# One-hot products in place of scatters for the last expert's rows, and a row-number matrix marked by GpSimd

## The chip, the cores and the metric

One core of a Trainium2 chip runs the whole program. The metric is the device time of one execution in microseconds, as a median over several runs. In this text PE is TensorE, DVE is VectorE, ACT is ScalarE, POOL is GpSimd and SP is the engine that only issues transfers (SyncE). Each engine works through its own queue in order; queues meet only at semaphores.

## What is computed

```python
# x: 2 x 512 tokens of 128 numbers
x = x + L0_ffn(L0_cond(x, ...))     # attention, then 8 experts of three layers, 2 per token
x = x + L1_ffn(L1_cond(x, cond))    # a projection per batch, then the part below

def L1_ffn(xt):                     # n = 1024 tokens, E = 8 experts, k = 2 choices
    cap = 320                       # 1.25 * n * k / E rows per expert
    top_logits, top_idx = top_k(xt @ gate_w, 2)
    probs = softmax over the two chosen
    rank = running count of the tokens that chose an expert, first choices first
    # a choice with rank >= cap is dropped
    exp_batches[e, rank] = xt[token]
    h = gelu(exp_batches[e] @ c_fc[e] + fc_bias[e])
    exp_out = h @ c_proj[e] + proj_bias[e]
    out[token] = sum over both choices of probs * exp_out[e, rank]
```

## The kernel before

The change lies in the second half's expert layer (from about 305 us on). Its 8 experts have 320 slots each, 2,560 in all; counted through, they make 20 chunks of 128 slots (CHUNKS), five to a pair of experts (PER_PAIR). An even expert has two whole chunks and the first 64 slots (LAST) of the pair's third one; the odd expert has the other 64 slots of that chunk and two whole ones. CT is 3. The first four experts (EARLY) get their rows from tokens that lie in SBUF, the other four from a copy in DRAM.

**The head.** PE multiplies tokens by the gate, and DVE picks the two experts of each token and its rank in each (L1788 to L1814). Then DVE's queue holds: eight marks for expert 0 (`mark(0)`, L1856: compare the slot numbers 1 to 320 with a token's slot, which gives a 128x320 one-hot matrix); two instructions for the low halves of the tokens (L1896, signal `xc_lo`); eight marks for expert 1; `split_slot_numbers` (L1819 to L1837): nine small instructions that split each choice's slot number into a chunk and a place in it, 16 marks of 128x128 (`within16`, L1832: which place), and two instructions for `chunk16` (which chunk, times the token's number). `row_numbers` (L1844 to L1848) follows when PE has multiplied the two.

PE's queue in the same stretch: `gather(0)`, eight products with the tokens' high halves and eight with the low ones (L1312; the low ones wait for `xc_lo`), `gather(1)` with sixteen more, `hidden(0)` (12 products, L1343), and only then `chunk_ids` (16 products, L1320), which makes for each of the 2,560 slots the number of the token in it. From that DVE derives `row1` (which row to gather) and `id1` (which row to scatter to).

**The middle.** POOL's queue is ten gathers and twenty scatters by indirect transfers of up to 128 rows each, in one order: `gather_rows(4)`, a wait until it has landed, `gather_rows(5)`, `scatter_rows(0)`, `gather_rows(6)`, `scatter_rows(1)`, `gather_rows(7)`, then `scatter_rows(2)` to `scatter_rows(7)` (L794 to L802). A scatter writes one chunk of results from `z_sb` to the DRAM table `y1`, at the row of token and choice (cleared early on). The chunk that two experts share is scattered with the odd one. PE goes on meanwhile: per expert `transpose_t` or `gather` for the next one, `hidden`, and `project` for the one before (L1354). DVE's part per expert is `copy_t` (L1863, L1864), `split_h` in two halves (L1873) and `add_bias` (L1883, L1887), whose end is the signal `z_ready`.

**The tail.** SP waits for all 20 scatters (L607) and reads the table back in token order, two transfers for each batch (`collect`, L583). For each batch ACT multiplies the second choices by their probabilities (L976); DVE adds the first choices times theirs (L1925, four instructions) and the weighted second ones (L1930), and SP stores the batch (L611).

**The same device, earlier.** The first expert layer already adds its last two blocks to the tokens by one-hot products: `spread_back` (L1264) multiplies 16 one-hot matrices of 128x128 (made by one 128x1024 comparison, L1770, against `place_no`) with the block's results, and DVE adds the products from PSUM to the tokens, four instructions for each batch (L1783).

Of the kernel before, what the change touches and what calls it, by code (L numbers as in the profile page):

```python
# [107 lines left out]
def build(nc, x, cond, mask, attn_w, attn_b, proj_w, proj_b, uk_w, uk_b, uv_w, uv_b,  # L108
          et, W1, b1, W2, b2, W3, b3, l1w, gate_w, c_fc, fc_b, c_proj, pr_b, out):
    ctx = ExitStack()  # L110
    with ctx:
# [58 lines left out]
        place_no = by_place(w_ring[0][:, :])  # L170
        onehot_back = [by_place(w_ring[1 + n][:, :]) for n in range(2)]
        place_id = sb("place_id", [P, 2, 2])
        iota_e = sb("iota_e", [P, R, E])
        base0 = sb("base0", [P, E])
        tcut = sb("tcut", [1, E, SLOTS0 // P])
# [85 lines left out]
        with ExitStack() as f0:  # L261
# [10 lines left out]
        hT = sb("hT", [P, 2, 2, HC, CAP], F16)  # L272
        z_sb = [w1_all[n // 3][:, :].bitcast(F32)[:, n % 3 * PER_PAIR * D:(n % 3 + 1) * PER_PAIR * D]
                .rearrange("p (c d) -> p c d", c=PER_PAIR) for n in range(PAIRS)]
        within16 = w_ring[0][:, :].bitcast(F16)[:, 0:2 * B * R * P].rearrange("p (n w) -> p n w", w=P)
        chunk16 = w_ring[1][:, :].bitcast(F16)[:, 0:2 * B * R * CHUNKS].rearrange("p (n c) -> p n c", c=CHUNKS)

        def own_chunks(e):
# [24 lines left out]
        def sems(names):  # L303
# [41 lines left out]
                "x1_ready xc_done xc_ready xcT_done xcT_ready lg_done cnt1_ready rank1_done dl_ready th_ready "  # L345
                "xc_out split_slots id_done id1_ready row1_ready")
        fc_hi, fc_lo, hid_done, hT_hi = sems("fc_hi fc_lo hid_done hT_hi")
        xc_hi, xc_lo, onehot_ready, early_done, tgT_hi, p_ready, weighted = sems(
            "xc_hi xc_lo onehot_ready early_done tgT_hi p_ready weighted")
        tt_done, tgT_ready, fc_done, hT_ready, z_done, z_ready, r_ready, out_sent = sems(  # L350
# [128 lines left out]
        def _(sp):  # L479
# [123 lines left out]
            for b in range(B):  # L603
                sp.wait_ge(xc_ready, b + 1)
                sp.dma_start(xc_d[1 + b * S:1 + (b + 1) * S].rearrange("(p r) d -> p r d", r=R),
                             sent[:, b, 0, :, 0:D]).then_inc(xc_out, 16)
            sp.wait_ge(z_out, 16 * CHUNKS)  # L607
            collect(y1_d, back1_in)
            for b in range(B):
                sp.wait_ge(r_ready, b + 1)  # L610
# [5 lines left out]
        def _(pool):  # L616
# [120 lines left out]
            for i in range(NB):  # L737
# [26 lines left out]
                if i == 0:  # L764
# [4 lines left out]
                    y0_d, bass.IndirectOffsetOnAxis(ap=ids, axis=0),  # L769
                    y_sb[:, i % 2, :], None).then_inc(y_out[i % 2], 16)  # L770

            def gather_rows(e):

                pool.wait_ge(xc_out, 16 * B)
                pool.wait_ge(row1_ready, 1)
                first = 0 if e % 2 == 0 else CT
                for c in range(first, CT if e % 2 == 0 else PER_PAIR):
                    j = e // 2 * PER_PAIR + c
                    pool.indirect_dma_start(  # L779
                        tg[:, (e - EARLY) // 2, c, :], None, xc_d,  # L780
                        bass.IndirectOffsetOnAxis(ap=row1[:, j:j + 1], axis=0)).then_inc(tg_in[e - EARLY], 16)

            def scatter_rows(e):

                pool.wait_ge(id1_ready, 1)
                pool.wait_ge(z_ready, e + 1)
                first = 0 if e % 2 == 0 else CT - 1
                for c in range(first, CT - 1 if e % 2 == 0 else PER_PAIR):
                    j = e // 2 * PER_PAIR + c
                    pool.indirect_dma_start(  # L790
                        y1_d, bass.IndirectOffsetOnAxis(ap=id1[:, j:j + 1], axis=0),
                        z_sb[e // 2][:, c, :], None).then_inc(z_out, 16)

            gather_rows(EARLY)  # L794
            pool.wait_ge(tg_in[0], 16 * CT)
# [2 lines left out]
            for e in range(EARLY + 2, E):  # L798
                gather_rows(e)
                scatter_rows(e - EARLY - 1)  # L800
            for e in range(E - EARLY - 1, E):
                scatter_rows(e)  # L802


# [177 lines left out]
        def _(pe):  # L982
# [392 lines left out]
                    project(e - 1)  # L1375
            project(E - 1)


        @block.vector
        def _(dve):  # L1380
# [435 lines left out]
            def split_slot_numbers():  # L1816

                flat = lambda t: t[:, :, :, :].rearrange("p k b r -> p (k b r)")
                step(dve.tensor_reduce(flat(rank_f), pick[:, :, :, :, :].rearrange("p k b r e -> p (k b r) e"),  # L1819
                                       AX_X, ALU.add))  # L1820
                ts(flat(lost), flat(rank_f), float(CAP), float(DROPPED), ALU.is_ge, ALU.mult)
                for k in range(2):
                    ins = dve.scalar_tensor_tensor(out=slot_f[:, k], in0=top_f[:, :, :, k], scalar=float(CAP),
                                                   in1=rank_f[:, k], op0=ALU.mult, op1=ALU.add)
                step(ins)
                step(tt(flat(slot1), flat(slot_f), flat(lost), ALU.add))
                ts(at_chunk[:, 0, :], flat(slot1), P - 1, None, ALU.bitwise_and)
                step(ts(at_chunk[:, 1, :], flat(slot1), P.bit_length() - 1, None, ALU.arith_shift_right))
                copy(at_chunk_f[:, 1, :], at_chunk[:, 1, :])
                step(ts(at_chunk_f[:, 0, :], at_chunk[:, 0, :], 1.0, None, ALU.add))  # L1830
                for n in range(2 * B * R):
                    ins = ts(within16[:, n, :], slot_no[:, 0:P], at_chunk_f[:, 0, n:n + 1], None, ALU.is_equal)  # L1832
                ins.then_inc(split_slots, 1)
                wide = [P, 2 * B * R, CHUNKS]
                step(tt(chunk16, chunk_no[:, :].rearrange("p (o c) -> p o c", o=1).broadcast_to(wide),
                        at_chunk_f[:, 1, :].rearrange("p (n o) -> p n o", o=1).broadcast_to(wide), ALU.is_equal))
                tt(chunk16, chunk16, flat(token_id).rearrange("p (n o) -> p n o", o=1).broadcast_to(wide),  # L1837
                   ALU.mult).then_inc(split_slots, 1)

            def row_numbers():  # L1840

                dve.wait_ge(id_done, 1)
                ids = bank(5)[:, 0:CHUNKS]
                ts(is_second[:, :], ids, float(B * S), float(-B * S), ALU.is_gt, ALU.mult)  # L1844
                step(ts(is_free[:, :], ids, 0.0, None, ALU.is_equal))
                tt(row1[:, :], is_second[:, :], ids, ALU.add).then_inc(row1_ready, 1)  # L1846
                step(tt(is_free[:, :], is_free[:, :], free_row[:, :], ALU.mult))
                tt(id1[:, :], is_free[:, :], ids, ALU.add).then_inc(id1_ready, 1)  # L1848

            def mark(e):  # L1850

# [39 lines left out]

            tt(dl[:, :, :], top_v[:, :, :, 0], top_v[:, :, :, 1], ALU.subtract).then_inc(dl_ready, 1)
            mark(0)
            for b in range(B):
                dve.wait_ge(xc_hi, b + 1)
                dve.scalar_tensor_tensor(out=xc16[1][:, b].rearrange("p (r d) -> p r d", d=D),  # L1896
# [3 lines left out]
            for e in range(E):  # L1900
                if e + 1 < EARLY:
                    mark(e + 1)
                if e >= EARLY:
                    copy_t(e)
                if e == 0:
                    dve.wait_ge(consts, 2)
                    split_slot_numbers()
                    row_numbers()
                    dve.wait_ge(th_ready, 1)
                    ts(p_sb[:, 0], th[:, :, :], 0.5, 0.5, ALU.mult, ALU.add)  # L1910
                    ts(p_sb[:, 1], th[:, :, :], -0.5, 0.5, ALU.mult, ALU.add).then_inc(p_ready, 1)
                if e:
                    split_h(e - 1)
                if e >= 2:
                    add_bias(e - 2)
# [2 lines left out]
            add_bias(E - 1)  # L1918


            dve.wait_ge(p_ready, 1)
            for b in range(B):
                dve.wait_ge(back1_in[b], 32)
                for r in range(R):
# [2 lines left out]
                                                   op0=ALU.mult, op1=ALU.add)  # L1927
                step(ins)
                dve.wait_ge(weighted, b + 1)
                tt(x_sb[:, b], x_sb[:, b], back[:, 1, b], ALU.add).then_inc(r_ready, 1)  # L1930


# [27 lines left out]
```

## Time and profile before

| | us |
|---|---|
| median of 3 runs | 383.07 (380.86 to 384.19) |
| the profiled execution | 383.05 |
| its span in the trace | 381.3 |
| DVE busy / PE busy / POOL busy / ACT busy | 275.5 / 297.2 / 156.6 / 184.9 |

The span runs from the first instruction to the last recorded event; some 1.75 us of the execution's time lie outside it. All times in the rows below are microseconds from the span's start. Two instructions of DVE or of POOL overlap a little in the records, so the spacing of their starts is what one costs its queue. The granted clock of TensorE (PEclk) is 0.5 at 1.2 GHz and 1.0 at 2.4 GHz.

### The profile page before, as it was taken

The numbers are of one execution on the slowest core, as the hardware profiler recorded it, in microseconds if no ns is written. First come the engines' busy times: TensorE is split into PE (matmuls) and PEld (weight loads), VectorE is DVE, ScalarE is ACT, GpSimd is POOL, SyncE is SP. The second block draws the span as 40 slices with busy tenths as digits, with TensorE's granted clock in tenths as the row PEclk, the third lists the DMA queues.
The fourth block names the chain that finished last, engine by engine and source line by source line (L and its number), as shares of the span: only waits on it lengthen the run. The fifth ranks groups of instructions, "written<-read, shape, count | busy, mean of one in ns | idle before, by whom it ended". The sixth has DMA issues, their size and how long they took to land.

```text
span 381.3 us, 7670 instructions
## 1 busy us (share of the span) xinstructions
PE 297.2 (78%) x2431; PEld 184.8 (48%) x2441; DVE 275.5 (72%) x722; ACT 184.9 (48%) x410; POOL 156.6 (41%) x239
## 2 busy tenths in 40 slices
PE   3956678798887777648778799999988858899920
PEld 2553334333343424335455466666654855678710
DVE  3687879788997572687688488888887489756603
ACT  7540456567674452414544255555553132777602
POOL 8303075654753347746135222332222000478760
PEclk9966899999999997559999899999999886999975
DMA  5489448985530004622546611121100320111114
GB/s 164 182 208 252 175 152 244 308 286 159 156 107 8 3 0 130 202 84 62 188 133 187 188 29 28 43 66 29 29 16 15 112 57 1 22 47 45 50 48 165
DMA packets 21029, 41.75 MB, mean 109 GB/s; under 512 B 3294, under 2 KB 11710, under 8 KB 20992
## 3 DMA queue, kind: packets, MB, share of 16 engines
q0 software_dynamic: 8288, 27.05, 23.1%
q1 hardware_dynamic: 11998, 12.85, 12.6%
q10 hardware_dynamic: 706, 1.38, 1.0%
q8 instruction: 21, 0.34, 0.4%
q14 instruction: 16, 0.13, 0.1%
HBM read 26.59 MB, written 14.43 MB: 108 GB/s over the span
## 4 chain that ended last, share of the span: by engine, by line
PE 33%; DVE 29%; issue 11%; POOL 11%; DMA 6%; ACT 6%; ACTq 1%; SPq 1%; DVEq 1%; POOLq 0%
PE pair L1197 7%; DVE mA L1551 6%; POOL y_rows L790 5%; PE bank L1094 3%; PE bank L1207 3%; POOL tg L779 3%; DVE w_sb L1490 2%; PE pair L1053 2%; ACT h L883 2%; DVE z L1678 2%; PE bank L1086 2%; POOL x_slots L718 2%; PE bank L1218 2%; DMA qr<-mrow 2%; PE pair L1185 2%
## 5 line engine op out<-in xcount | busy, mean ns | idle before, releaser
L1197 PE MATMUL pair<-w_sb,h 128*128 (+1 forms) x276 | 65.0, 386 | 4.1 <-DVE w_sb L1490 3.0
L692 POOL TENSOR_SCALAR_AFFINE_SELECT p_ring<-p_ring 128x128 f32<-128x128 f32 (+2 forms) x88 | 39.9, 469 | 60.8 <-ACT p_ring L872 60.1
L1551 DVE TENSOR_REDUCE mA<-pair 128x2 f32<-128x256 f32 (+3 forms) x64 | 50.3, 817 | 12.3 <-PE pair L1055 12.1
L872 ACT ACTIVATE p_ring<-bank 128x512 f32<-128x512 f32 (+1 forms) x88 | 44.5, 568 | 29.7 <-PE bank L1073 29.5
L883 ACT ACTIVATE h<-pair,cols 128x128 f32<-128x128 f32 x92 | 26.3, 370 | 56.8 <-PE pair L1185 55.4
L768 POOL DMA_INDIRECT y_rows<-y_sb,id_now x19 | 22.2, 1166 | 69.5 <-DVE y_sb L1709 65.6
L1197 PEld LDWEIGHTS pair<-w_sb,h 128*128 128x128 f16 x276 | 25.9, 98 | 33.7 <-DVE w_sb L1490 3.2
L847 ACT ACTIVATE w_sb<-w_ring 128x1024 f16<-128x1024 f32 x24 | 25.4, 1060 | 27.5 <-DMA w_ring<-in_L_ffn_W_dram 27.5
L1053 PE MATMUL pair<-kr,qr 128*128 128x128 bf16 (+3 forms) x121 | 32.2, 320 | 5.1 <-DVE mA L1551 4.0
L883 ACT ACTIVATE h<-bank,cols 128x128 f32<-128x128 f32 x92 | 26.6, 387 | 11.2 <-PE bank L1207 11.1
L1073 PE MATMUL bank<-qr,kr 128*128 128x384 bf16 (+3 forms) x125 | 28.9, 300 | 2.1 <-ACT p_ring L872 1.5
L1490 DVE SCALAR_TENSOR_TENSOR w_sb<-w_ring,w_sb 128x1024 f16<-128x1024 f32 x24 | 29.5, 1229 | 0.1
L1055 PE MATMUL pair<-causal_a,identb 128*128 128x128 bf16 x128 | 27.0, 231 | 1.1 <-DVE mA L1551 0.7
L779 POOL DMA_INDIRECT tg<-xc_rows,row x10 | 11.6, 1157 | 36.4 <-DVE row L1846 31.9
L1053 PEld LDWEIGHTS pair<-kr,qr 128*128 128x128 bf16 x128 | 12.9, 103 | 27.0 <-DVE mA L1551 15.6
L676 POOL DMA_DIRECT2D w_ring<-in_L_ffn_W_dram x24 | 18.5, 774 | 17.4 <-DMA kr<-k_rows 15.9
L1094 PE MATMUL bank<-p_ring,v_sb 128*9 128x512 f32 (+3 forms) x256 | 23.2, 435 | 1.2 <-POOL p_ring L692 1.2
L790 POOL DMA_INDIRECT y_rows<-w_sb,id x20 | 21.3, 1063 | 6.3 <-issue 6.3
L718 POOL DMA_INDIRECT x_slots<-sent,slot x16 | 17.6, 1100 | 10.1 <-issue 4.3
L1873 DVE SCALAR_TENSOR_TENSOR hT<-w_sb,hT 128x640 f16<-128x640 f32 x16 | 13.1, 824 | 11.5 <-ACT hT L969 11.5
L1207 PE MATMUL bank<-ident,z 128*128 128x128 f32 x92 | 15.0, 286 | 8.0 <-DVE z L1678 7.1
L1686 DVE TENSOR_SCALAR h<-h 128x512 f16<-128x512 f32 x23 | 10.0, 436 | 14.6 <-ACT h L883 14.6
(313 smaller groups left out, 618.6 us busy)
## 6 DMA issues: line engine op xcount, KB each, us to landing
w_ring<-in_L_ffn_W_dram POOLq DMA_DIRECT2D x24, 512.0 KB, 5.2
x_slots<-w_sb POOLq DMA_DIRECT2D x4, 1032.0 KB, 10.3
fc_sb<-in_L_ffn_c_fc_dram POOLq DMA_DIRECT2D x4, 512.0 KB, 4.1
cp_sb<-in_L_ffn_c_proj_dram POOLq DMA_DIRECT2D x4, 512.0 KB, 5.6
back<-y_rows SPq DMA_DIRECT2D x8, 256.0 KB, 3.3
kr<-k_rows SPq DMA_DIRECT2D x8, 204.0 KB
qr<-q_rows SPq DMA_DIRECT2D x8, 192.0 KB
xg<-x_slots SPq DMA_DIRECT2D x20, 64.5 KB, 2.1
```

The lines of the kernel that those rows point to most:

```text
L692: pool.affine_select(out=probs, in_=probs, compare_op=ALU.is_ge, fill=0.0, base=0, pattern=[[0, heads], [1, P]], channel_multiplier=-1).th ...
L790: pool.indirect_dma_start(y1_d, bass.IndirectOffsetOnAxis(ap=id1[:, j:j + 1], axis=0), z_sb[e // 2][:, c, :], None).then_inc(z_out, 16)
L872: act.activation(p_ring[:, w % P_RING, 0:width], bank(4 + v % 3)[:, 0:width], ACT.Exp).then_inc(exp_done, 1)
L883: ins = act.activation(to[:, c * P:(c + 1) * P], got[:, c * P:(c + 1) * P], ACT.Gelu, bias=cols[:, bass.ds(e * HC + (bias_row + c), 1)], s ...
L1053: mm(to[:, 0:n_keys], qr[:, n % SLOTS, j, t * P:(t + 1) * P], kr[:, n % SLOTS, j, IMG:IMG + n_keys], start=True, stop=False)
L1055: ins = mm(to[:, t * P:n_keys], identb[:, :], causal_a[:, :], start=False, stop=True)
L1073: ins = mm(to[:, i * width:(i + 1) * width], kr[:, n % SLOTS, j0 + i, IMG + kc * P:IMG + (kc + 1) * P], qr[:, n % SLOTS, j0 + i, kc * P:], ...
L1094: ins = mm(bank(7)[32 * j:32 * j + HD + 1, kc * P:], v_sb[:, b, kc, g * G + j, :], p_ring[:, w % P_RING, i * width:(i + 1) * width], start ...
L1197: ins = mm(bank(3), h1[:, s, hq, k * P:(k + 1) * P], w2_sb[k][wq][:, bass.ds(e * HID, HID)], start=(k == 0 and n == 0), stop=(k == HC - 1 ...
L1207: ins = tr(bank(4)[:, m * P:(m + 1) * P], z32[:, m * P:(m + 1) * P], ident[:, :])
L1490: dve.scalar_tensor_tensor(out=lo, in0=w_ring[n % W_RING][:, :], scalar=W_UP, in1=hi, op0=ALU.mult, op1=ALU.subtract).then_inc(w_lo, 1)
L1551: dve.tensor_reduce(mA[:, b, t, g * G + 2 * hp:g * G + 2 * hp + 2], got[:, :, 0:(t + 1) * P], AX_X, ALU.max).then_inc(a_used, 1)
```

## The change

Four things are done. `split_slot_numbers` (now only its nine small instructions) moves ahead of the two `xc_lo` instructions. The 16 marks of `within16` go from DVE to POOL's queue, ahead of its first gather, and lie in another buffer (so that `place_no` stays valid). Expert 7's three scatters go, and the 64 rows that expert 6 has in the shared chunk get a scatter of their own: 18 in place of 20. In their stead, DVE marks three one-hot matrices (128x1024 each) of expert 7's rows in the loop's turns 5, 6 and 7 and works out its probabilities in turn 4; PE, after its last `project`, multiplies them with expert 7's results, 24 products of 128x128 in fp32 into two banks of PSUM; DVE adds these to the tokens last, four instructions for each batch.

```diff
+        own_onehot = [by_place(t) for t in (w2_sb[0][0][:, 0:2 * B * S].bitcast(F32), ...
-        within16 = w_ring[0][:, :].bitcast(F16)...
+        within16 = w_ring[2][:, :].bitcast(F16)...
 # SP
-            sp.wait_ge(z_out, 16 * CHUNKS)
+            sp.wait_ge(z_out, 16 * (CHUNKS - CT + 1))
 # POOL, ahead of gather_rows(EARLY)
+            pool.wait_ge(places_ready, 1)
+            for n in range(2 * B * R):
+                ins = pool.tensor_scalar(within16[:, n, :], slot_no[:, 0:P], at_chunk_f[:, 0, n:n + 1], None,
+                                         ALU.is_equal)
+            ins.then_inc(split_slots, 1)
 # POOL, scatter_rows
+                if e == E - 2:
+                    j = e // 2 * PER_PAIR + CT - 1
+                    pool.indirect_dma_start(
+                        y1_d, bass.IndirectOffsetOnAxis(ap=id1[0:LAST, j:j + 1], axis=0),
+                        z_sb[e // 2][0:LAST, CT - 1, :], None).then_inc(z_out, 16)
...
-            for e in range(E - EARLY - 1, E):
+            for e in range(E - EARLY - 1, E - 1):
                 scatter_rows(e)
 # PE
             project(E - 1)
+            pe.wait_ge(z_ready, E)
+            for b in range(B):
+                for r in range(R):
+                    for c in range(CT):
+                        pe.wait_ge(own_marked, c + 1)
+                        ins = mm(bank(b)[:, r * D:(r + 1) * D], own_onehot[c][:, b, r, :],
+                                 z_sb[PAIRS - 1][:, PER_PAIR - CT + c, :], start=(r == 0 and c == 0),
+                                 stop=(c == CT - 1), skip_group_check=True)
+                ins.then_inc(own_spread, 1)
 # DVE, split_slot_numbers
-                step(ts(at_chunk_f[:, 0, :], at_chunk[:, 0, :], 1.0, None, ALU.add))
-                for n in range(2 * B * R):
-                    ins = ts(within16[:, n, :], slot_no[:, 0:P], at_chunk_f[:, 0, n:n + 1], None, ALU.is_equal)
-                ins.then_inc(split_slots, 1)
+                ts(at_chunk_f[:, 0, :], at_chunk[:, 0, :], 1.0, None, ALU.add).then_inc(places_ready, 1)
+            def chunk_matrix():
...
+                dve.wait_ge(places_ready, 1)
                 wide = [P, 2 * B * R, CHUNKS]
...
+            def last_places():
+                j = CHUNKS - CT
+                dve.memset(own_place[0:P - LAST, 0:1], 0.0)
+                copy(own_place[P - LAST:P, 0:1], row1[P - LAST:P, j:j + 1])
+                copy(own_place[:, 1:CT], row1[:, j + 1:CHUNKS])
+                dve.wait_ge(p_ready, 1)
+                tt(own_p[:, :, :], oh[:, 0, :, :, E - 1], p_sb[:, 0], ALU.mult)
+                tt(own_p2[:, :, :], oh[:, 1, :, :, E - 1], p_sb[:, 1], ALU.mult).then_inc(own_id, 1)
+                dve.wait_ge(own_id, 1)
+                step(tt(own_p[:, :, :], own_p[:, :, :], own_p2[:, :, :], ALU.add))
 # DVE, order of the work
             mark(0)
+            dve.wait_ge(consts, 2)
+            split_slot_numbers()
             for b in range(B):
                 dve.wait_ge(xc_hi, b + 1)
...
                 if e >= EARLY:
                     copy_t(e)
                 if e == 0:
-                    dve.wait_ge(consts, 2)
-                    split_slot_numbers()
+                    chunk_matrix()
                     row_numbers()
...
+                if e == EARLY:
+                    last_places()
+                if EARLY < e <= EARLY + CT:
+                    c = e - EARLY - 1
+                    ts(own_onehot[c], place_no, own_place[:, c:c + 1], None, ALU.is_equal).then_inc(own_marked, 1)
                 if e:
                     split_h(e - 1)
...
                 dve.wait_ge(weighted, b + 1)
-                tt(x_sb[:, b], x_sb[:, b], back[:, 1, b], ALU.add).then_inc(r_ready, 1)
+                step(tt(x_sb[:, b], x_sb[:, b], back[:, 1, b], ALU.add))
+                dve.wait_ge(own_spread, b + 1)
+                for r in range(R):
+                    ins = dve.scalar_tensor_tensor(out=x_sb[:, b, r, :], in0=bank(b)[:, r * D:(r + 1) * D],
+                                                   scalar=own_p[:, b, r:r + 1], in1=x_sb[:, b, r, :],
+                                                   op0=ALU.mult, op1=ALU.add)
+                ins.then_inc(r_ready, 1)
```

## Rows read from the trace of the kernel before

**Rows 1.** waits, 312 to 382: engine, line, waited for: us in total, times, longest

```profile
POOL tg L779 <- DVE row L1846: 31.9, 1, 31.9
```

**Rows 2.** chain of waits: start us, us, what

```profile
317.97 5.33 PE pair L1312 x24
...
324.93 0.40 PE bank L1320 x16
...
326.62 0.75 POOL tg L779
...
369.26 2.22 DMA y_rows<-w_sb,id
...
371.87 3.06 DMA back<-y_rows
```

**Rows 3.** timeline of DVE: start us, us, engine, line, operation [idle before]

```profile
316.62 1.29 DVE L1896 SCALAR_TENSOR_TENSOR w_sb<-sent,w_sb 128x512 f16<-128x512 f32 x2
317.82 1.79 DVE L1856 TENSOR_SCALAR w_sb<-slot_no,sel 128x320 f16<-128x320 f16 x8
319.52 0.29 DVE L1819 TENSOR_REDUCE rank_f<-pick 128x16 f32<-128x128 f32 x1
...
320.98 2.69 DVE L1832 TENSOR_SCALAR w_ring<-slot_no,at_chunk_f 128x128 f16<-128x128 f16 x16
...
324.11 0.49 DVE L1837 TENSOR_TENSOR w_ring<-w_ring,token_id 128x320 f16<-128x320 f16 x1
```

**Rows 4.** timeline of PE, products with the one-hot matrices

```profile
315.36 2.29 PE L1312 MATMUL pair<-w_sb 128*128 128x320 f16 x8 [2.45 <-DVE w_sb L1856]
...
333.23 2.35 PE L1312 MATMUL pair<-w_sb 128*128 128x320 f16 x16
```

**Rows 5.** busy time by stretch: us, PE, PEld, DVE, ACT, POOL, PEclk, DMA, GB/s

```profile
318.00:322.00 4.00, 4.00 (x16) 2.31 (x17) 3.83 (x24) 0.54 (x2) 0.00 (x0) 0.52 0.00 0
322.00:326.00 4.00, 3.32 (x38) 2.42 (x36) 3.14 (x18) 3.06 (x7) 0.00 (x0) 1.00 0.00 2
```

**Rows 6.** timeline of POOL in the setup

```profile
4.75 0.30 POOL L630 TENSOR_SCALAR_AFFINE_SELECT identb<-identb 128x128 bf16<-128x128 bf16 x1
5.00 0.30 POOL L632 TENSOR_SCALAR_AFFINE_SELECT identh<-identh 128x128 f16<-128x128 f16 x1
...
9.26 1.14 POOL L664 TENSOR_TENSOR mres<-mask_sb,mpart 2x512 f32<-2x512 f32 x1
```

**Rows 7.** timeline of DVE and POOL in the attention

```profile
49.68 1.22 DVE L1490 SCALAR_TENSOR_TENSOR w_sb<-w_ring,w_sb 128x1024 f16<-128x1024 f32 x1
...
49.78 1.27 POOL L692 TENSOR_SCALAR_AFFINE_SELECT p_ring<-p_ring 128x128 f32<-128x128 f32 x1 [0.25 <-ACT p_ring L872]
```

**Rows 8.** timeline of POOL, scatters of result rows

```profile
357.48 1.30 POOL L790 DMA_INDIRECT y_rows<-w_sb,id  x1 [0.31 <-issue]
...
366.73 0.96 POOL L790 DMA_INDIRECT y_rows<-w_sb,id  x1 [0.30 <-issue]
...
369.26 0.96 POOL L790 DMA_INDIRECT y_rows<-w_sb,id  x1 [0.30 <-issue]
```

**Rows 9.** timeline of DVE and POOL, marks beside a gather

```profile
326.19 1.90 DVE L1856 TENSOR_SCALAR w_sb<-slot_no,sel 128x320 f16<-128x320 f16 x8
...
327.90 1.03 POOL L779 DMA_INDIRECT tg<-xc_rows,row  x1 [0.30 <-issue]
```

**Rows 10.** timeline of DVE: a 128x1024 mark, a split

```profile
289.33 0.81 DVE L1770 TENSOR_SCALAR w_ring<-w_ring,place_id 128x1024 f32<-128x1024 f32 x1
...
346.64 0.82 DVE L1873 SCALAR_TENSOR_TENSOR hT<-w_sb,hT 128x640 f16<-128x640 f32 x1 [0.56 <-ACT hT L969]
```

**Rows 11.** timeline of DVE: PSUM rows added to tokens

```profile
303.96 0.89 DVE L1783 SCALAR_TENSOR_TENSOR x_sb<-bank,x_sb 128x128 f32<-128x128 f32 x4
```

**Rows 12.** timeline: PE's products with token one-hots, DVE's last bias

```profile
302.72 2.02 PE L1264 MATMUL bank<-y_sb,w_ring 128*128 128x128 f32 x16 [0.58 <-DVE y_sb L1709]
...
364.63 0.29 DVE L1887 SCALAR_TENSOR_TENSOR w_sb<-bank,prb_sb 64x128 f32<-64x128 f32 x1
```

More of the change, by code:

```diff
@@ L172, in build @@
         place_id = sb("place_id", [P, 2, 2])
+        own_place = sb("own_place", [P, CT])
+        own_p = sb("own_p", [P, B, R])
+        own_p2 = sb("own_p2", [P, B, R])
+        own_onehot = [by_place(t) for t in (w2_sb[0][0][:, 0:2 * B * S].bitcast(F32),
+                                            w2_sb[0][0][:, 2 * B * S:4 * B * S].bitcast(F32),
+                                            w2_sb[0][1][:, 0:2 * B * S].bitcast(F32))]
         iota_e = sb("iota_e", [P, R, E])
@@ L274, in build @@
                 .rearrange("p (c d) -> p c d", c=PER_PAIR) for n in range(PAIRS)]
-        within16 = w_ring[0][:, :].bitcast(F16)[:, 0:2 * B * R * P].rearrange("p (n w) -> p n w", w=P)
+        within16 = w_ring[2][:, :].bitcast(F16)[:, 0:2 * B * R * P].rearrange("p (n w) -> p n w", w=P)
         chunk16 = w_ring[1][:, :].bitcast(F16)[:, 0:2 * B * R * CHUNKS].rearrange("p (n c) -> p n c", c=CHUNKS)
@@ L347, in build @@
         fc_hi, fc_lo, hid_done, hT_hi = sems("fc_hi fc_lo hid_done hT_hi")
+        places_ready, own_marked, own_spread, own_id = sems("places_ready own_marked own_spread own_id")
         xc_hi, xc_lo, onehot_ready, early_done, tgT_hi, p_ready, weighted = sems(
@@ L1829, in split_slot_numbers @@
                 copy(at_chunk_f[:, 1, :], at_chunk[:, 1, :])
-                step(ts(at_chunk_f[:, 0, :], at_chunk[:, 0, :], 1.0, None, ALU.add))
-                for n in range(2 * B * R):
-                    ins = ts(within16[:, n, :], slot_no[:, 0:P], at_chunk_f[:, 0, n:n + 1], None, ALU.is_equal)
-                ins.then_inc(split_slots, 1)
+                ts(at_chunk_f[:, 0, :], at_chunk[:, 0, :], 1.0, None, ALU.add).then_inc(places_ready, 1)
+            def chunk_matrix():
+                flat = lambda t: t[:, :, :, :].rearrange("p k b r -> p (k b r)")
+                dve.wait_ge(places_ready, 1)
                 wide = [P, 2 * B * R, CHUNKS]
@@ L1918, in _ @@
             add_bias(E - 1)
-            dve.wait_ge(p_ready, 1)
             for b in range(B):
```

## The prediction

> **What bounds the kernel now.** I read the list of waits first, then the chain that ended last, then each engine's timeline in that stretch. The list says that POOL sat for 31.9 us until DVE had the row numbers [rows 1]; after that its gathers and scatters follow each other almost without a stop. The chain shows the same order: PE's products for experts 0 and 1, the products that give row numbers at 324.93, POOL's first gather at 326.62, POOL alone until its last scatter starts at 369.26, 2.22 us until that has landed, 3.06 us for the table's way back [rows 2], then DVE's tail. So four things set the end: when the row numbers come, how many transfers POOL issues, how long each takes, and DVE's work after the table is back. PE and DVE between 327 and 365 have slack; DVE's last bias of expert 7 starts at 364.63 [rows 12] and is not on the chain.
>
> **The change part by part.** All sums are against the profiled execution's 383.05 us, which is the median of the runs (383.07) to within 0.02.
>
> *Two scatters fewer.* Before, expert 7's scatters are the last three. After, the half chunk takes the first of these places, so the last issue is the one that now stands at 366.73 in place of 369.26 [rows 8]: 2.53 us saved. No row has a scatter of 64 rows; it can cost as much as 128 rows (0.96, with 0.30 before it) or about half, which would save another 0.5. I take 0.96, since every scatter row reads that when undisturbed.
>
> *The split of slot numbers moved forward.* Its nine instructions take from 319.52 to the first mark at 320.98, 1.46 us, and now stand ahead of the two low-half instructions, which before began at 316.62 and released PE at 317.97 [rows 2, 3]. Nothing covers this: PE had finished the high-half products and stood idle for them. PE's 24 products, the 12 of expert 0 and the row-number products behind them all move by 1.46. The last start at 324.93 + 1.46 = 326.39.
>
> *Sixteen marks off DVE.* They took from 320.98 to about 323.6 there [rows 3]. That gains nothing: the row-number products are queued on PE behind expert 0's, and DVE had its two matrices ready at 324.11 + 0.49 = 324.60, before PE got to them at 324.93 [rows 2, 3].
>
> *Sixteen marks on POOL.* They can start at 316.62 + 1.46 = 318.08, and behind them wait all gathers. No row shows this operation on POOL. From below, a select over 128x128 of 16 bits is issued every 0.25 us; from above, a two-operand instruction of 512 columns takes 1.14 [rows 6]. So 4.0 to 18.2 us, done at 322.1 to 336.3. I take 0.3, near the select, which has the same number of columns and one tensor input: done at 322.9, with 3.5 us to spare. PE's 326.39 is reached late only from (326.39 - 318.08) / 16 = 0.52 us each.
>
> *DVE and POOL in each other's way.* A select of POOL took 1.27 us, as long as the 1.22 us instruction of DVE that began 0.1 before it [rows 7]; alone a select of that width takes 0.30 [rows 6]. In the new head POOL's marks meet the two low-half instructions, which like that one have two inputs in SBUF, and the eight marks for expert 1. If POOL only waits, it loses up to 1.29 + 1.79 us [rows 3] out of the 3.5 to spare, and the path loses nothing. If each of these ten instructions waits for a POOL mark of 0.3, DVE is 3.0 late, and so is PE. TensorE's clock adds to that: the granted clock was 0.52 from 318 to 322 and 1.00 from 322 [rows 5], so it rose in the course of the unbroken run that began at 317.97. Eight products took 2.29 us at 1.2 GHz, sixteen took 2.35 at 2.4 GHz [rows 4]: 0.29 against 0.15 each. If the rise comes a little later with respect to the work, each product that falls before it costs 0.14 more. For both together I take 0.5, out of 0 to 3.3 (the upper end is worked out below).
>
> The Trainium skill speaks against the change here: "SBUF — State Buffer", section "Who interferes with whom", says that DVE and GpSimd share one pair of ports, that whichever instruction starts first has it to its end, and that the other stands still. The rows with 1.27 beside 1.22 agree for POOL's side. If DVE were held up for each of its ten instructions in the same way, the sum would be 2.5 higher than mine.
>
> *Work in the loop.* Three comparisons of 128x1024 (0.81 us each) enter DVE's turns 5 to 7 between the copy and the split; there DVE idled 0.56 [rows 10], and the split's second half waits for ACT anyway, so PE loses nothing. Turn 4 gets six small instructions, about a microsecond at 1.46 / 9 each, under the same cover. Without it, the 0.25 that sticks out of 0.56 would be lost in each turn. For POOL the comparisons matter more: scatters that fell beside a split took 1.30 and not 0.96 [rows 8]. Three collisions of 0.34 would be 1.0; with none it is 0, and fully blocked (0.81 each) it is 2.4. I take 0.5. The same skill page, in its part on DVE blocking transfers issued by GpSimd, would have POOL stand still for the whole of each; the trace doesn't bear that out, since a gather beside eight marks of DVE took 1.03 [rows 9]. By the page the sum would rise by 1.9.
>
> *PE's 24 products at the end.* They wait for expert 7's last bias, at 364.63 + 0.29 + 2.5 (the head's shift) = 367.4. Sixteen such products took 2.02 us [rows 12], so 24 take 3.0, or 6 at half the clock, and end by 373.4. DVE wants them after the table is back (371.87 + 3.06 = 374.93 [rows 2], and its older instructions for the batch come first): hidden, with over 1.5 us left. Nothing stands behind them on PE.
>
> *DVE's tail.* Each batch adds four instructions that read PSUM, 0.89 us a batch [rows 11], and one more wait for its own last instruction, taken as 0.02. DVE is alone on the path there, batch after batch, so both count: +1.8.
>
> Sum: 1.46 + 0.5 + 0.5 - 2.53 + 1.8 = +1.73. 383.05 + 1.73 = 384.8 us. What the two scatters bring is spent by the tail (1.8) and the later row numbers (2.0).
>
> **The rivals.** *POOL's marks end last* (slower). Place: PE's wait ahead of the row-number products. At 0.7 us each they end at 318.08 + 11.2 = 329.3, 2.9 after PE's 326.39; this takes the place of the 0.5: 383.05 + 1.46 + 2.9 + 0.5 - 2.53 + 1.8 = 387.2. At 1.14 each the marks end 9.9 late and it is 394.2. It decides from 0.52 each. For it: POOL's two-operand row, and DVE in its way. Against it: the select at 0.25.
>
> *The clock stays low through the head* (slower). If PE has to wait for marks and its run is broken, all 36 products may go at 0.29: 10.3 us, where the trace has 324.93 - 317.97 = 6.96. That is 3.3 more in place of 0.5, 387.6. For it: the clock was low until the unbroken run. Against it: at 1.46 later the run can be just as unbroken.
>
> *The head gives the shift back* (a little faster). If the clock rises at the start of the low-half products, 24 of them take 3.5 and not 5.33 us, a gain of 1.8; with no collisions and half a scatter's price: 383.05 + 1.46 - 1.8 - 2.53 - 0.5 + 1.8 = 381.5. Against it: PE's idle time before them is longer than now, which gives the clock no reason to rise earlier.
>
> *Something saves much more*, for example fewer collisions on POOL all along: to be faster by 1% it has to win 5.5 us over my sum, and I see no row for that.
>
> **How the numbers follow.** A measurement of this kernel tells about 1%, 3.8 us, from no change. My sum 0.62 (383.3 with no collisions and half a scatter's price, to 386.8 with twice the collisions); marks late 0.16, of which 0.12 is past 386.9; clock low 0.08, of which 0.06; shift given back 0.08; much faster 0.06. The sum's own upper end gives another 0.02 of slower. Faster 0.06, same 0.74, slower 0.20. The range goes from 382.4 (between the sum's lower end and 381.5) to 388.0 (the clock's rival and the marks at up to 0.75 each).
>
> **What would show it.** In the profile after: POOL's marks spaced at 0.25 to 0.4 and done before PE's expert 0; the low-half products starting near 319.4 to 320; the first gather at 328 to 329 and not at 326.62; 18 scatters; the last one starting near 369.2 (366.73 + 1.46 + 0.5 + 0.5), where the last one started before; the table's way back still 3 us; DVE's tail from the table's arrival 1.8 us longer. The forecast is wrong if POOL's first gather starts at or before 327 (then the kernel is faster), if the marks take over 0.52 each, or if DVE waits for PE's products in the tail.

## The result and the profile after

The changed kernel takes 387.17 us (median of 6 runs, 382.56 to 389.56) where the one before takes 382.72 (6 runs). The ratio is 1.0105, interval 1.0059 to 1.0151: slower by about 1%. (Ratios, here and below, are taken over the executions in the chip's faster state alone, so they can differ a little from the quotient of two medians.) The forecast was 384.8 in a range of 382.4 to 388.0.

The profiled execution after is the shortest of the six (382.56 us, span 380.7), and its span must not be set against the one before as it stands. Up to the first mark for expert 0 both programs run the same instructions, but that mark starts at 314.92 before and at 308.39 after: the clock granted to TensorE on the way differs, in the stretch from 150 to 220 for one 0.82 against 0.88.

In the window views, columns as in [rows 5], before and then after:

```profile
150.00:220.00 70.00, 51.19 (x393) 32.98 (x393) 51.08 (x156) 28.09 (x75) 33.03 (x33) 0.82 0.50 153
```

```profile
150.00:220.00 70.00, 51.59 (x427) 34.17 (x425) 53.63 (x160) 30.07 (x84) 32.57 (x33) 0.88 0.49 147
```

So I count from the first mark on. DVE's timeline before has it at

```profile
314.92 1.79 DVE L1856 TENSOR_SCALAR w_sb<-slot_no,sel 128x320 f16<-128x320 f16 x8
```

The rest takes 381.31 - 314.92 = 66.4 us before and 380.71 - 308.39 = 72.3 after: 5.9 us more. PE's timeline after answers to [rows 2, 4]; the last line here is the kernel before at the place of the one above it:

```profile
308.83 2.29 PE L1330 MATMUL pair<-w_sb 128*128 128x320 f16 x8 [2.45 <-DVE w_sb L1898]
312.75 4.99 PE L1330 MATMUL pair<-w_sb 128*128 128x320 f16 x24 [1.63 <-DVE w_sb L1940]
...
318.39 0.98 PE L1361 MATMUL bank<-tgT,w_ring 128*128 128x320 f16 x6
322.20 0.56 PE L1338 MATMUL bank<-w_ring 128*128 128x20 f16 x16 [2.83 <-POOL w_ring L781]
324.08 4.42 PE L1330 MATMUL pair<-w_sb 128*128 128x320 f16 x16 [1.31 <-DVE w_sb L1898]
```

```profile
326.63 2.91 PE L1312 MATMUL pair<-w_sb 128*128 128x320 f16 x16 [1.32 <-DVE w_sb L1856]
```

The low-half products start 4.36 us after the first mark, 3.05 before: the moved split costs 1.3. Then the surprise: expert 0 is done at 319.37, and PE stands idle for 2.83 us until POOL has marked. POOL's timeline (after, then the first scatter before) and DVE's show why:

```profile
311.60 10.55 POOL L781 TENSOR_SCALAR w_ring<-slot_no,at_chunk_f 128x128 f16<-128x128 f16 x16 [21.73 <-DVE at_chunk_f L1858]
324.08 1.05 POOL L792 DMA_INDIRECT tg<-xc_rows,row  x1 [1.93 <-DVE row L1876]
...
335.02 1.00 POOL L803 DMA_INDIRECT y_rows<-w_sb,id  x1 [2.86 <-DVE w_sb L1929]
```

```profile
335.47 0.99 POOL L790 DMA_INDIRECT y_rows<-w_sb,id  x1 [0.49 <-issue]
```

```profile
308.39 1.78 DVE L1898 TENSOR_SCALAR w_sb<-slot_no,sel 128x320 f16<-128x320 f16 x8
...
311.41 1.29 DVE L1940 SCALAR_TENSOR_TENSOR w_sb<-sent,w_sb 128x512 f16<-128x512 f32 x2
312.61 2.35 DVE L1898 TENSOR_SCALAR w_sb<-slot_no,sel 128x320 f16<-128x320 f16 x8
```

POOL's sixteen marks take 10.55 us and end at 322.15. That is 0.66 each on the mean, but not evenly: the first took 1.50 and the fifth 0.90, each beside instructions of DVE with two inputs in SBUF, and the others 0.60 to 0.63. DVE's eight marks take 2.35 where they took 1.79 [rows 3]. The first gather is at 324.08, 15.69 us from the first mark (11.70 before, [rows 2]). And POOL waits again: 2.86 us for expert 1's results ahead of its first scatter, where it had waited 0.49. PE is late with those because the clock fell. It was still granted in full during PE's 2.83 us of idle time and in the row-number products, and at half from 322.80 on, when PE had stopped once more, for 1.31 us, to wait for expert 2's marks:

```profile
316.00:322.20 6.20, 3.37 (x25) 2.20 (x23) 0.00 (x0) 4.09 (x8) 6.15 (x11) 1.00 0.00 0
322.20:322.80 0.60, 0.56 (x16) 0.47 (x16) 0.00 (x0) 0.00 (x0) 0.00 (x0) 0.99 0.00 0
322.80:323.40 0.60, 0.00 (x0) 0.00 (x0) 0.53 (x5) 0.00 (x0) 0.00 (x0) 0.50 0.00 0
323.50:329.50 6.00, 5.42 (x21) 2.96 (x22) 5.29 (x21) 1.01 (x3) 3.19 (x3) 0.50 0.16 34
```

Expert 2's sixteen products took 4.42 us in that stretch, and 2.91 before. The end of POOL's queue and the tail answer to [rows 8, 11]; the last line is where the tail starts before:

```profile
365.07 0.97 POOL L803 DMA_INDIRECT y_rows<-w_sb,id  x1 [0.31 <-issue]
366.35 0.91 POOL L808 DMA_INDIRECT y_rows<-w_sb,id  x1 [0.30 <-issue]
```

```profile
372.04 1.14 DVE L1972 SCALAR_TENSOR_TENSOR x_sb<-back,p_sb,x_sb 128x128 f32<-128x128 f32 x4 [7.54 <-DMA back<-y_rows]
373.48 0.69 DVE L1977 TENSOR_TENSOR x_sb<-x_sb,back 128x512 f32<-128x512 f32 x1 [0.30 <-ACT back L994]
374.20 1.13 DVE L1980 SCALAR_TENSOR_TENSOR x_sb<-pair,own_p,x_sb 128x128 f32<-128x128 f32 x4
...
376.41 0.69 DVE L1977 TENSOR_TENSOR x_sb<-x_sb,back 128x512 f32<-128x512 f32 x1
377.13 1.13 DVE L1980 SCALAR_TENSOR_TENSOR x_sb<-pair,own_p,x_sb 128x128 f32<-128x128 f32 x4
```

```profile
375.03 1.14 DVE L1925 SCALAR_TENSOR_TENSOR x_sb<-back,p_sb,x_sb 128x128 f32<-128x128 f32 x4 [10.11 <-DMA back<-y_rows]
```

The last scatter (64 rows, 0.91 us) starts 1.28 after the one before it. In the tail each batch has four instructions with 1.13 us, not the 0.89 of [rows 11]. From DVE's first instruction on the table to the end of the span it is 8.67 us, before (375.03 to 381.31) 6.28.

So the 5.9 us are: first gather +4.0 (moved split 1.3, idle for the marks 2.8, expert 0's products 0.3 faster, rest 0.2), from there to the first scatter +2.1 (10.94 against 8.85), loop +0.05, two scatters -2.5, landing and table -0.1, tail +2.4.

### The profile page after: what moved, and what is told of

Same layout as the page of the kernel before. It is cut to its first block, busy times and chain, and to the rows that moved or that the text cites. A ratio compares the mean times of both kernels' runs of the same rounds, so it can differ in the third digit from the quotient of the medians.

```text
span 380.7 us, 7793 instructions
## 1 busy us (share of the span) xinstructions
PE 299.1 (79%) x2489; PEld 186.9 (49%) x2489; DVE 277.6 (73%) x723; ACT 185.1 (49%) x410; POOL 164.7 (43%) x253
## 4 chain that ended last, share of the span: by engine, by line
PE 31%; DVE 30%; POOL 12%; issue 11%; ACT 7%; DMA 6%; ACTq 1%; DVEq 1%; SPq 0%; POOLq 0%
DVE mA L1579 6%; PE pair L1215 6%; POOL y_rows L803 4%; PE bank L1112 3%; POOL w_ring L781 3%; PE bank L1225 3%; PE pair L1071 3%; DVE w_sb L1518 2%; ACT h L901 2%; DVE z L1706 2%; POOL x_slots L725 2%; PE bank L1104 2%; PE bank L1236 2%; DMA qr<-mrow 2%; PE pair L1203 2%
## 5 line engine op out<-in xcount | busy, mean ns | idle before, releaser
L1215 PE MATMUL pair<-w_sb,h 128*128 (+1 forms) x276 | 63.3, 379 | 3.9 <-DVE w_sb L1518 3.0
L1071 PE MATMUL pair<-kr,qr 128*128 128x128 bf16 (+3 forms) x128 | 33.3, 318 | 5.4 <-DVE mA L1579 4.3
L1091 PE MATMUL bank<-qr,kr 128*128 128x512 bf16 (+3 forms) x128 | 30.0, 302 | 1.9 <-ACT p_ring L890 1.5
L803 POOL DMA_INDIRECT y_rows<-w_sb,id x17 | 18.6, 1091 | 7.7 <-issue 4.9
L1203 PEld LDWEIGHTS pair<-xgT,w_sb 128*128 (+1 forms) x276 | 17.7, 100 | 5.4 <-DVE xgT L1699 0.9
```

Of the source, the lines that this page charges most:

```text
L803: pool.indirect_dma_start(y1_d, bass.IndirectOffsetOnAxis(ap=id1[:, j:j + 1], axis=0), z_sb[e // 2][:, c, :], None).then_inc(z_out, 16)
L1071: mm(to[:, 0:n_keys], qr[:, n % SLOTS, j, t * P:(t + 1) * P], kr[:, n % SLOTS, j, IMG:IMG + n_keys], start=True, stop=False)
L1091: ins = mm(to[:, i * width:(i + 1) * width], kr[:, n % SLOTS, j0 + i, IMG + kc * P:IMG + (kc + 1) * P], qr[:, n % SLOTS, j0 + i, kc * P:], ...
L1215: ins = mm(bank(3), h1[:, s, hq, k * P:(k + 1) * P], w2_sb[k][wq][:, bass.ds(e * HID, HID)], start=(k == 0 and n == 0), stop=(k == HC - 1 ...
```

## Experiments

All starts in this table are counted from the first mark for expert 0 of the same profile, and so is the end of the span, which I call the stretch. The starts are those of one profiled execution of each kernel; the ratio is that of the medians against the kernel before, with its interval.

| kernel | row-number products | first gather | first scatter | last scatter | end | ratio |
|---|---|---|---|---|---|---|
| before | 9.85 | 11.70 | 20.55 | 54.34 | 66.4 | |
| after | 13.81 | 15.69 | 26.63 | 57.96 | 72.3 | 1.0105 (1.0059 to 1.0151) |
| products only | 9.73 | 11.59 | 21.57 | 52.84 | 67.0 | 0.9958 (0.9913 to 1.0002) |
| marks on POOL only | 13.79 | 15.69 | 26.41 | 60.25 | 72.7 | 1.0145 (1.0083 to 1.0207) |
| split moved only | 12.21 | 14.07 | 22.91 | 56.68 | 69.1 | 1.0024 (0.9985 to 1.0063) |
| half of the marks on POOL | 11.43 | 13.30 | 22.19 | 53.50 | 67.8 | 0.9996 (0.9954 to 1.0038) |
| first gap of PE filled | 13.81 | 15.68 | 26.22 | 57.53 | 71.7 | 1.0131 (1.0076 to 1.0186) |
| both gaps filled | 15.44 | 17.30 | 26.19 | 57.49 | 71.8 | 1.0103 (1.0070 to 1.0137) |
| products only, added early | 9.82 | 11.68 | 20.52 | 51.79 | 64.2 | 0.9949 (0.9904 to 0.9994) |

**The two halves of the change.** First the products without the marks, which are on DVE again, with the split behind expert 1's marks:

```diff
-            pool.wait_ge(places_ready, 1)
...
+                for n in range(2 * B * R):
+                    ins = ts(within16[:, n, :], slot_no[:, 0:P], at_chunk_f[:, 0, n:n + 1], None, ALU.is_equal)
...
-            dve.wait_ge(consts, 2)
-            split_slot_numbers()
...
+                    dve.wait_ge(consts, 2)
+                    split_slot_numbers()
```

> The last expert's products in place of scatters, as in the change; the marks of the row-number matrix back on DVE and the split of slot numbers back in its old place. Measured from the start of the first mark to the end of the span, which is 66.4 us before and 72.3 after. Theory 1 (POOL's sixteen marks, 0.6 us each, end last in the head, 4.0 us late, and TensorE's clock falls in the idle time, 2.1 us more): the head is that of before, two scatters save 2.5, the tail costs 2.4, so 66.2 to 66.8 and the ratio to before is 1.000. Rival (the head's cost is the split that moved forward, and the rest of the loss lies in the loop and the tail): 72.3 less 1.5, so 70.8, ratio 1.010.

Measured: 67.0 us from the first mark, ratio 0.9958, an interval that just holds 1. The head is that of before, the last scatter 1.5 earlier, the tail longer. It is theory 1's number but for 0.2; the rival's 70.8 is out. The scatters save 1.5 here and not 2.5 because the clock fell in this execution too (0.51 from 323.1 to 326.4, where expert 2's products took 4.04 us and POOL then waited 1.94), though no marks were late: PE had stopped for 0.66 and 1.31 us ahead of it. Then the other half, with twenty scatters and the old tail:

```diff
-            sp.wait_ge(z_out, 16 * (CHUNKS - CT + 1))
+            sp.wait_ge(z_out, 16 * CHUNKS)
...
-            for e in range(E - EARLY - 1, E - 1):
+            for e in range(E - EARLY - 1, E):
                 scatter_rows(e)
...
-            pe.wait_ge(z_ready, E)
...
-                if e == EARLY:
-                    last_places()
...
```

> The other half alone: the split of slot numbers moved forward and the marks on POOL; all twenty scatters and the tail of before. Theory 1: 66.4 + 4.0 + 2.1 = 72.5 us from the first mark to the end, ratio 1.016; the first gather 4.0 us later with respect to the first mark. Rival: only the 1.5 us of the moved split and some collisions, 68 to 68.5 us, ratio 1.005.

Measured: 72.7, first gather 4.0 later than before, 1.0145; PE idles 3.05 us for the marks:

```profile
324.24 0.98 PE L1356 MATMUL bank<-tgT,w_ring 128*128 128x320 f16 x6
328.26 0.59 PE L1333 MATMUL bank<-w_ring 128*128 128x20 f16 x16 [3.05 <-POOL w_ring L781]
```

The whole loss lies in this half. The products and the scatters they replace come out nearly even, and the two ratios multiply to 1.010, that of the whole change.

**The move and the marks told apart.** The split moved forward, the marks on DVE behind expert 1's, and neither POOL's marks nor the products; beside the lines of the last run:

```diff
-            pool.wait_ge(places_ready, 1)
...
                 dve.wait_ge(places_ready, 1)
+                for n in range(2 * B * R):
+                    ins = ts(within16[:, n, :], slot_no[:, 0:P], at_chunk_f[:, 0, n:n + 1], None, ALU.is_equal)
...
```

> The split of slot numbers moved forward as in the change, but the sixteen marks stay on DVE, behind expert 1's marks; all twenty scatters and the tail of before. Theory 1: what is left is the 1.46 us by which the low-half products start later, 67.9 us from the first mark to the end, up to 68.5 if the clock rises later; ratio 1.004. Rival (the move is the cost, whoever makes the marks): the same as with the marks on POOL.

```profile
317.26 6.38 PE L1320 MATMUL pair<-w_sb 128*128 128x320 f16 x24 [1.63 <-DVE w_sb L1923]
...
325.10 0.55 PE L1328 MATMUL bank<-w_ring 128*128 128x20 f16 x16
```

Measured: 69.1 and 1.0024, which can't be told from no change. The first gather is 2.4 later, not 1.46: the products start 4.37 after the first mark (+1.3) and take 6.38 us, the clock having risen later, where they took 5.33 [rows 2]. That makes 2.4 of the 2.7 us, and the tail was 0.3 longer; so the stretch lies above theory 1's 68.5, and far from the 72.7 of the rival. The move costs 1.3 plus what the clock makes of it; the marks on DVE delay nothing: PE goes from expert 0 to the row-number products without a stop.

Then the dose, the kernel after with eight marks on each engine (POOL's line first, then DVE's):

```diff
-            for n in range(2 * B * R):
+            for n in range(8):
...
+                for n in range(8, 2 * B * R):
...
```

> The changed kernel with eight of the sixteen marks on POOL and eight on DVE, behind expert 1's marks. Theory 1 (POOL's marks count only as far as they end after PE has got to the row-number products): eight take some 5.9 us from 3.2 us after the first mark, so they end at 9.1, where PE gets to the products at 11.0 to 12.2; the first gather starts as with the split moved alone, 13.1 to 14.1 us after the first mark and not 15.7, and the stretch from the first mark to the end is 68.0 to 70.7 and not 72.3. Rival (POOL's marks cost by holding DVE up, in proportion to their number): half of the loss stays, first gather at 14.9 or later, stretch 71.

```profile
314.23 6.22 POOL L781 TENSOR_SCALAR w_ring<-slot_no,at_chunk_f 128x128 f16<-128x128 f16 x8 [21.72 <-DVE at_chunk_f L1858]
324.31 1.05 POOL L792 DMA_INDIRECT tg<-xc_rows,row  x1 [3.86 <-DVE row L1879]
```

```profile
321.63 0.98 PE L1361 MATMUL bank<-tgT,w_ring 128*128 128x320 f16 x6
322.44 0.55 PE L1338 MATMUL bank<-w_ring 128*128 128x20 f16 x16
```

POOL's eight marks end at 320.45, before PE starts on expert 0's layer (320.81); PE doesn't stop, the first gather is at 13.3, the stretch 67.8, the ratio 0.9996. Eight marks make no wait, and the other eight put the first gather 2.4 us later: not in proportion, but by what ends after PE gets there. The rival (14.9 or later, 71) is out.

**What a mark costs on POOL.** The kernel after with POOL's sixteen marks twice, and other instructions of POOL's between the two sets, four of each kind:

```diff
...
+            for kind in range(5):
+                for n in range(4):
+                    w = (256, 64, 128, 128, 128)[kind]
...
+                    if kind < 2:
+                        ins = pool.tensor_scalar(to, src, at_chunk_f[:, 0, n:n + 1], None, ALU.is_equal)
+                    elif kind == 2:
+                        ins = pool.tensor_scalar(to, src, 5.0, None, ALU.is_equal)
...
```

> The changed kernel with a repeat of POOL's sixteen marks and then sets of four other instructions on POOL ahead of the real marks: comparisons of 256 and of 64 columns, comparisons of 128 columns with a constant in place of a number per partition, additions of a number per partition, and plain copies. It prices one instruction each by the spacing of starts. Theory A (the columns cost): 256 columns take about 0.97 us and 64 about 0.39, and a constant changes nothing. Theory B (fetching the number per partition costs): a constant brings 128 columns to 0.25 to 0.3, and 64 columns still take 0.5. The copy is expected at 0.25 either way. The time as a whole grows by some 18 us.

The timeline of POOL: comparisons with 256 columns (in a window that ends before those with 64), then, in order, comparisons with a constant, additions, copies, and the second set of sixteen marks, with nothing of DVE's beside it:

```profile
326.52 3.61 POOL L790 TENSOR_SCALAR w_ring<-slot_no,at_chunk_f 128x256 f16<-128x256 f16 x4
```

```profile
331.98 2.29 POOL L792 TENSOR_SCALAR w_ring<-slot_no 128x128 f16<-128x128 f16 x4
334.37 2.36 POOL L794 TENSOR_SCALAR w_ring<-slot_no,at_chunk_f 128x128 f16<-128x128 f16 x4
336.79 0.99 POOL L796 COPY w_ring<-slot_no 128x128 f16<-128x128 f16 x4
337.88 9.26 POOL L799 TENSOR_SCALAR w_ring<-slot_no,at_chunk_f 128x128 f16<-128x128 f16 x16
```

By the spacing of starts: 256 columns 0.90, 64 columns 0.41, 128 columns 0.58; a constant 0.59, an addition 0.58, a copy 0.24. Theory A: some 2.5 ns for each column on top of 0.25, and where the number comes from doesn't matter. The stretch is 91.7 us, 19.4 more than after, where some 18 were expected for the inserted work.

**The clock.** PE's idle times were filled with products that nothing reads. First the one ahead of the row-number products:

```diff
+                    for n in range(24):
+                        mm(bank(4)[:, 0:CAP], xc16[0][:, 0, 0:D], onehot[0][:, 0, :], start=True, stop=True)
                     chunk_ids()
```

> The changed kernel with 24 extra products of 128x320 on PE between expert 0's hidden layer and the row-number products, into a bank of PSUM that nothing reads there; they fill PE's idle time while POOL marks. Theory 1: the granted clock stays up, expert 2's sixteen products take 2.4 to 2.9 us and not 4.4, POOL's wait for expert 1's result ahead of its first scatter falls from 2.9 to under 1 us, and the stretch from the first mark to the end goes from 72.3 to 70.2. Rival (POOL's wait comes from PE's late start alone): the wait stays near 2.9 us and the stretch at 72.3 or, by the extra work, above.

This missed: the stretch is 71.7, POOL's wait 2.09, and expert 2's products still took 4.15:

```profile
321.47 3.42 PE L1392 MATMUL bank<-w_sb 128*128 128x320 f16 x24
...
326.60 4.15 PE L1330 MATMUL pair<-w_sb 128*128 128x320 f16 x16 [1.32 <-DVE w_sb L1900]
```

The window views:

```profile
325.30:326.60 1.30, 0.00 (x0) 0.03 (x1) 1.21 (x10) 0.00 (x0) 0.00 (x1) 1.00 0.00 0
326.60:328.10 1.50, 1.42 (x7) 0.64 (x7) 1.50 (x8) 0.00 (x0) 1.20 (x2) 1.00 0.01 5
328.20:331.50 3.30, 3.30 (x14) 1.95 (x14) 3.11 (x10) 0.85 (x2) 1.89 (x2) 0.50 0.27 63
```

The clock stayed up through the filled gap and also through the next one, the 1.32 us in which PE waits for DVE's marks; it fell behind that gap, some 1.6 us after PE had gone on with expert 2's products (not in the gap, as the next expectation has it). So both gaps were filled, with 24 and 8 products:

```diff
+                    for n in range(24):
+                        mm(bank(4)[:, 0:CAP], xc16[0][:, 0, 0:D], xc16[0][:, 0, 0:CAP], start=True, stop=True)
                     chunk_ids()
+                    for n in range(8):
+                        mm(bank(4)[:, 0:CAP], xc16[0][:, 0, 0:D], xc16[0][:, 0, 0:CAP], start=True, stop=True)
```

> The changed kernel with extra products on PE in both of its idle times: 24 of 128x320 ahead of the row-number products and 8 behind them, until expert 2's marks are there; nothing reads them. With the first gap alone filled the granted clock still fell, 17.3 us after the first mark, in the second gap. Theory 1: with both filled the clock stays up, expert 2's sixteen products take 2.4 to 2.9 us, POOL's wait ahead of its first scatter is under 1 us, and the stretch is 70 us. Rival (the wait is not the clock's): the wait stays at 2.1 or more, the stretch at 71.7 or above.

```profile
324.49 3.42 PE L1392 MATMUL bank<-w_sb 128*128 128x320 f16 x24
...
328.15 1.25 PE L1395 MATMUL bank<-w_sb 128*128 128x320 f16 x8
329.62 2.96 PE L1330 MATMUL pair<-w_sb 128*128 128x320 f16 x16 [0.22 <-DVE w_sb L1902]
```

```profile
336.73 1.28 POOL L792 DMA_INDIRECT tg<-xc_rows,row  x1 [0.30 <-issue]
338.50 1.00 POOL L803 DMA_INDIRECT y_rows<-w_sb,id  x1 [0.49 <-issue]
```

Now expert 2's products take 2.96 us, POOL waits 0.49, and from the first gather to the first scatter it is 8.89 us: before 8.85, after 10.94. The other profiles agree: where the clock was granted in full from the row-number products to the first scatter (before, split moved, half of the marks, both gaps filled, added early) that part takes 8.84 to 8.89, and where it fell (after, products only, marks only, first gap filled, and the run with the prices) 9.85 to 10.94. So the 2.1 us in the loop are the clock's.

What makes it fall isn't shown. In all three executions with sixteen marks on POOL and no fill it fell; but it also fell without late marks (products only, first gap filled), and it stayed up in four kernels with the gap of 1.3 us open, so that one execution doesn't show that the fill kept it up. Nor do the medians decide how much of this a usual execution pays: after and half of the marks lie 3.8 us apart, the later gather alone would make 2.4, and either ratio is known to some 1.7 us.

The stretch as a whole is 71.8 and not 70, since the clock had risen late in this execution (24 products in 6.34 us) and the fill then ran on 1.6 us past the marks. As a remedy it is none.

**A version that drops the loss.** Products only, and DVE adds them while it waits for the table:

```diff
             for b in range(B):
+                dve.wait_ge(own_spread, b + 1)
+                for r in range(R):
+                    ins = dve.scalar_tensor_tensor(out=x_sb[:, b, r, :], in0=bank(b)[:, r * D:(r + 1) * D], ...
+                step(ins)
+            for b in range(B):
                 dve.wait_ge(back1_in[b], 32)
...
```

> Products in place of the last expert's scatters as in the run with the products only (marks on DVE, split in its old place), and DVE adds them to the tokens before it waits for the table instead of after. DVE is idle for 7.5 us ahead of the table there. Theory 1: the tail is that of before, 2.4 us shorter than with the addition last, so 64.4 to 64.9 us from the first mark to the end where it was 67.0, and the ratio to before 0.989. Rival (PE's products end so late that the addition of the second batch collides with the table's arrival): 65.5 to 66, ratio 0.993.

```profile
367.85 5.62 PE L1396 MATMUL pair<-w_sb 128*128 128x128 f32 x48 [0.82 <-DVE w_sb L1927]
```

```profile
370.83 1.13 DVE L1970 SCALAR_TENSOR_TENSOR x_sb<-pair,own_p,x_sb 128x128 f32<-128x128 f32 x4 [3.04 <-PE pair L1396]
373.58 1.12 DVE L1970 SCALAR_TENSOR_TENSOR x_sb<-pair,own_p,x_sb 128x128 f32<-128x128 f32 x4 [1.62 <-PE pair L1396]
375.25 1.14 DVE L1977 SCALAR_TENSOR_TENSOR x_sb<-back,p_sb,x_sb 128x128 f32<-128x128 f32 x4 [0.55 <-DMA back<-y_rows]
```

Measured: 64.2 us from the first mark, 2.2 less than before and 2.8 less than with the addition last. Of the 2.8, 1.9 lie in the tail (6.77 us, 8.68 with the addition last) and 1.1 ahead of the first scatter, where the clock had fallen in that run. The profiled execution is the longest of the twelve (383.76), by what lies ahead of the first mark (at 317.82). The second batch's addition ends at 374.70, 0.55 ahead of the table, so it is just hidden, and the rival's collision isn't there. The ratio missed theory 1 all the same: 0.9949, interval 0.9904 to 0.9994, where 0.989 was expected. So this version is faster than the kernel before by half a per cent, by an interval that ends just short of 1. That adding early beats adding last shows in the tails of two profiles alone; the medians (0.9949 and 0.9958) can't tell the two apart.

## Why the prediction held in its range and failed in a step

The time lies in the range, and the loss has the sign forecast, but the likeliest story was not the right one: the sum said 1.7 us, and the medians differ by 4.5. What decided is the first rival, to which I had given 0.16, and it was the rivals that had put the range's end at 388.0. The ratio is 4.0 us, just past the 3.8 from which I had spoken of slower (0.20) and not of the same (0.74). That the rival's 387.2 meets the median of 387.17 is luck: it has the marks' wait and 0.5 of collisions that were not there, and it lacks the clock's 2.1 us in the loop.

*The moved split* (1.46): right; 1.3 in the profile after, and in the run with the move alone.

*Sixteen marks on POOL* ("I take 0.3, near the select"; "3.5 us to spare"): this step failed. A mark costs 0.58 alone, 0.66 with DVE in the way; the limit I had worked out, 0.52, was passed, and 2.8 us of waiting came of it. Sixteen marks alone take 9.26 us; from 311.60 on they would have ended at 320.86, 1.5 after PE's 319.37. So by this estimate 1.5 of the 2.8 are the price, and 1.3 what DVE adds. I had taken the price from an instruction with the same columns, not the same operation. The other row in hand, 1.14 us for 512 columns [rows 6], gives 0.25 + (1.14 - 0.25) / 4 = 0.47 if 0.25 of it is fixed, much nearer, though still under the limit; I used it only as an upper bound, unscaled.

*DVE and POOL in each other's way* (0.5 with the clock): DVE's marks took 0.56 longer, which PE didn't notice, since it had work meanwhile. For POOL's side I had written that "the path loses nothing", since there were 3.5 us to spare; there were none. POOL's marks ended last, and so the 1.3 us that DVE cost them (10.55 against 9.26) were all PE's wait. With eight marks on POOL delays of that kind (6.22 us for eight, where eight alone take 4.6) cost nothing. The page "SBUF — State Buffer" of the Trainium skill, section "Who interferes with whom", has a DVE instruction with two inputs in SBUF contend with one of POOL's that reads SBUF, over ports that they share and that one of them holds at a time. The timelines fit that: POOL's first mark, issued beside two of DVE's two-input instructions (1.29 us together), took 1.50 and not 0.60, and its fifth, beside another one (0.48), took 0.90.

*TensorE's clock*: I had it in the head alone. It fell behind the head, once the row-number products were done, and cost 2.1 us in the loop where I had counted nothing. Whether the late marks made it fall is open, as said above. The second rival had the clock, but in the wrong place: PE's run of 36 products was not broken.

*Collisions in the loop* (0.5): 0.05. From the first scatter to expert 6's second it is 30.00 us before and 30.05 after. DVE's three 128x1024 marks went where I had named (its idle time there was 0.56 us in two of the turns and 0.32 in the other, not 0.56 in all); three of POOL's scatters took 0.1 to 0.3 us longer beside them and others were shorter by as much in sum. The upper end of my sum, 386.8, was wrong by its own terms: twice the collisions make 384.8 + 0.5 + 0.5 = 385.8. The range didn't rest on it.

*Two scatters fewer* (-2.53): -2.5, and 64 rows cost 0.91 where 128 cost 0.96.

*PE's 24 products* (3.0 us): 5.62. One 128x1024 comparison makes eight matrices of 128x128, not sixteen as I have it in the description of the kernel before, and an fp32 product is two instructions: the trace shows 48 for 24, and the sixteen in 2.02 us [rows 12] were eight products. It stayed hidden behind the table, as forecast.

*DVE's tail* (1.8): 2.4. The mechanism is right, the price too low: these instructions multiply by a number per partition and took 1.13 for four, as the tail's older ones do (1.14), not 0.89 as those of [rows 11], which have the same shapes and multiply by a constant.

The terms that I had too low add up to 2.8 + 2.1 + 0.6 = 5.5, those too high to 1.0 and some tenths: 1.7 becomes 5.9 in this execution. The medians differ by 4.5; in how many executions the clock falls as in the profiled one is open.

## What to carry to other kernels

Work that another engine's queue hides anyway gains nothing by being moved to an idle engine; ask what is queued ahead of the consumer, and whether the slower engine still beats that. Price an instruction by a row with the same kind of operation, scaled by columns, and if the limit from which it decides (here 0.52) lies between two rows, give the rival that weight. What two engines cost each other counts in full on the one whose work ends last. And an addition that has its operands can go into the wait for a transfer and not behind it: here that took 1.9 us off the tail of the profile.

## What was not expected of the hardware

A comparison or an addition with a number on POOL costs about 2.5 ns for each column (0.41, 0.58 and 0.90 us for 64, 128 and 256), while a copy of 128 columns costs 0.24 and a select 0.25 [rows 6]. And with the same gap of 1.3 us on PE, which is in the kernel before as well, the granted clock fell behind it in some executions (first gap filled, and products only, which stopped for 0.66 us before it too) and not in others (before, the split moved, half of the marks, added early). Where it fell, the way from the first gather to the first scatter was 1.0 to 2.1 us longer.
